# Token loop of a fused Mamba and mixture-of-experts layer: vector instructions with two SBUF operands take one from PSUM

**Profile.** One profiled execution on the slowest core, in us unless ns is written; L12 is line 12 of the kernel. 1 busy time (PEld: TensorE's weight loads), 2 busy tenths in 40 slices (PEclk: granted clock), 3 DMA queues, 4 the chain that ended last, 5 costly groups with the idle time before them and its releaser, 6 DMA issues.

```text
span 1461.8 us, 34395 instructions
## 1 busy us (share of the span) xinstructions
PE 1321.7 (90%) x11551; PEld 1109.1 (76%) x11551; DVE 1004.7 (69%) x2322; ACT 875.4 (60%) x1610; POOL 749.2 (51%) x848
## 2 busy tenths in 40 slices
PE   5976899898999898999969899999979999999996
PEld 5974677677777676777747677777759999999995
DVE  3765989899999999999825777644425555555553
ACT  2313578788887777887645444545535565655653
POOL 5002577777777777777720355100025565565653
PEclk9997999999999999999969999999989999999998
DMA  8975223333333331222131222233322233223231
GB/s 204 248 193 148 71 65 96 101 103 119 101 96 119 119 105 57 78 81 73 66 116 62 89 84 87 82 100 102 93 81 78 80 88 90 80 83 92 85 89 23
DMA packets 110134, 143.52 MB, mean 98 GB/s; under 512 B 11555, under 2 KB 89230, under 8 KB 109879
## 3 DMA queue, kind: packets, MB, share of 16 engines
q1 hardware_dynamic: 96936, 109.60, 24.8%
q0 software_dynamic: 12992, 32.28, 8.1%
q10 hardware_dynamic: 80, 0.00, 0.0%
HBM read 95.11 MB, written 48.45 MB: 98 GB/s over the span
## 4 chain that ended last, share of the span: by engine, by line
PE 55%; DVE 20%; issue 8%; DMA 7%; ACT 5%; POOL 3%; SPq 1%; DVEq 0%; POOLq 0%; ACTq 0%
PE ps L1847 12%; PE ps L1798 7%; PE ps L1647 5%; PE ps L1867 4%; PE ps L1869 4%; PE ps L1868 4%; DVE arena L1237 3%; PE ps L1669 3%; DMA arena<-in_L_ffn_W_dram 3%; PE ps L1679 2%; PE ps L1811 2%; DMA w_all<-in_x_dram 2%; PE ps L1813 2%; PE ps L1812 2%; DVE arena L1161 2%
## 5 line engine op out<-in xcount | busy, mean ns | idle before, releaser
L1537 DVE SCALAR_TENSOR_TENSOR arena<-arena,g_scale 128x512 f16<-128x512 f32 x159 | 119.3, 750 | 135.6 <-ACT arena L1021 135.6
L839 POOL DMA_INDIRECT arena<-ffn_rows,arena x106 | 109.5, 1033 | 187.6 <-issue 187.3
L1018 ACT ACTIVATE arena<-ps,inv_h 128x512 f32<-128x512 f32 x159 | 107.3, 675 | 155.6 <-PE ps L1847 155.6
L1847 PE MATMUL ps<-arena,w_all 128*128 128x256 f16 x1590 | 186.3, 275 | 1.9 <-DVE arena L1547 1.9
L1497 DVE SCALAR_TENSOR_TENSOR arena<-arena,g_scale 128x768 f16<-128x768 f32 (+1 forms) x90 | 92.8, 1039 | 128.8 <-ACT arena L1008 128.8
L1847 PEld LDWEIGHTS ps<-arena,w_all 128*128 x1590 | 154.9, 98 | 22.8 <-issue 2.3
L847 POOL DMA_INDIRECT out_dram<-arena x106 | 107.6, 1015 | 125.2 <-DVE arena L1553 106.9
L1005 ACT ACTIVATE arena<-ps,inv_h 128x768 f32<-128x768 f32 (+1 forms) x90 | 79.9, 888 | 148.6 <-PE ps L1798 148.6
L1798 PE MATMUL ps<-arena,w_all 128*128 128x384 f16 (+1 forms) x900 | 157.5, 328 | 11.1 <-DMA arena<-n_cols 11.1
L1867 PE MATMUL ps<-w_all,arena 128*128 x636 | 156.5, 246 | 1.0 <-DVE arena L1553 1.0
L1869 PE MATMUL ps<-w_all,arena 128*128 x636 | 156.5, 246 | 0.0
(11 more groups left out here) (287 smaller groups left out, 3428.1 us busy)
## 6 DMA issues: line engine op xcount, KB each, us to landing
ffn_rows<-arena SPq DMA_DIRECT2D x30, 576.0 KB, 3.6
arena<-in_txt_dram SPq DMA_DIRECT2D x128, 96.0 KB
arena<-in_L_ffn_W_dram SPq DMA_DIRECT2D x18, 576.0 KB, 6.0
w_all<-in_x_dram SPq DMA_DIRECT2D x16, 588.0 KB
n_cols<-arena SPq DMA_DIRECT2D x30, 288.0 KB, 3.2
arena<-n_cols SPq DMA_DIRECT2D x30, 288.0 KB, 3.1
ffn_rows<-arena SPq DMA_DIRECT2D x29, 289.5 KB, 2.7
arena<-ffn_rows SPq DMA_DIRECT2D x29, 288.0 KB, 2.9
```

Of the source, the lines that this page charges most:

```text
L1537: dve.scalar_tensor_tensor(g_lo[t.par][:, cs, :], g32[i].rearrange("p (c t) -> p c t", c=2), g_scale[:, 0:1], g_hi[t.par][:, cs, :], ALU.m ...
L1847: last = nc.tensor.matmul(o, W[0:n, bass.ds(e, 1), c * P:(c + 1) * P], r, start=m == 0, stop=m == 4)
```

**Starting point.**

| | before |
|---|---|
| median, lowest and highest of three runs, us | 1464.6, 1459.97, 1465.11 |
| the profiled execution's own time; its span, us | 1463.54; 1461.8 |
| granted TensorE clock, mean | 0.961 |
| busy, us: PE, DVE, ACT, POOL | 1321.7, 1004.7, 875.4, 749.2 |
| the product `G_m` of the 30 groups starts, us | 148.3 first, 724.3 last |
| DVE's share of the chain that ended last | 20% |
| PE's share of the chain that ended last | 55% |

**Task.**

```python
zxbcdt = x_t @ W_in                       # z 384, x 384, B 64, C 64, dt 6
xBC = silu(xBC * w_last + conv_b)
dt = softplus(dt + dt_bias);  dA = exp(dt * A)
h = h * dA + (dt * x) outer B
y = einsum(h, C) + D * x
y = y * silu(z)
y = y * rsqrt(mean(y * y) + EPS) * norm_w
out = y @ W_out                           # added to the residual; then layer norm,
# softmax over 9 experts, gelu(x W1 + b1) W2 + b2 of expert 0 and of the best one, mixed
```

**Modification.**

`a_` (dt times A) is no longer formed: the product of A and the causal counts is made once ahead of the loop (`A_causal`), `dts` is computed a second time into bank 1, and `decay_in` is the product of these two. The exponential stays in bank 6, where DVE reads it. The sum of y and D x is written back to its bank, and the gated product reads it there. G goes to bank 0 rather than 7. W1B's low half moves from the step's start to its end. Waits follow the new places.

```diff
-        dtv, nabs, u_, den, rec, s_, w_, ser, relu, dts, a_ = [ar.take(SH) for _ in range(11)]
+        dtv, nabs, u_, den, rec, s_, w_, ser, relu, dts = [ar.take(SH) for _ in range(10)]
+        A_causal = ar.take(HEADS * TIMES)
...
+        G_BANK = 0
+        DTS_BANK, DTS_COL = 1, 400
+        EXP_BANK = 6
...
@@ ACT, step
                 if valid(prv):
                     at_least(act, L_mm, prv.n + 1)
-                    at_least(act, M_v, prv.n)
-                    at_least(act, M_g, 2 * prv.n)
-                    act.activation(decay, ps[:, 6, 0:GT * HEADS * TIMES], ACT.Exp).then_inc(E_done, 1)
+                    exps = ps[:, EXP_BANK, 0:GT * HEADS * TIMES]
+                    act.activation(exps, exps, ACT.Exp).then_inc(E_done, 1)
...
@@ DVE, ahead of the loop
+                ch.link(dve.tensor_tensor(A_causal.rearrange("p (h j) -> p h j", h=HEADS), neg_A[:, :].unsqueeze(2).to_broadcast([P, HEADS, TIMES]),
+                                          causal16[:, :].unsqueeze(1).to_broadcast([P, HEADS, TIMES]), ALU.mult))
...
@@ DVE, step
-                        at_least(dve, t2_mm, 3 * prv.n)
-                        at_least(dve, sq_done, 3 * prv.n)
-                    dve.tensor_tensor(y[:, k, :], ps[:, Y_BANK[k], 0:384], xD[:, k, :], ALU.add).then_inc(y1_done, 1)
+                    dve.tensor_tensor(ps[:, Y_BANK[k], 0:384], ps[:, Y_BANK[k], 0:384], xD[:, k, :], ALU.add).then_inc(y1_done, 1)
...
-                    dve.scalar_tensor_tensor(y[:, k, :], y[:, k, :], inv_in2[:, 0:1], zs[prv.par][:, k, :], ALU.mult, ALU.mult).then_inc(y2_done, 1)
+                    if k == 0:
+                        at_least(dve, t2_mm, 3 * prv.n)
+                        at_least(dve, sq_done, 3 * prv.n)
+                    dve.scalar_tensor_tensor(y[:, k, :], ps[:, Y_BANK[k], 0:384], inv_in2[:, 0:1], zs[prv.par][:, k, :], ALU.mult, ALU.mult).then_inc(y2_done, 1)
...
-                    dve.tensor_tensor(decay.rearrange("p (s j) -> p s j", j=TIMES), decay.rearrange("p (s j) -> p s j", j=TIMES),
+                    at_least(dve, M_v, prv.n)
+                    at_least(dve, M_g, 2 * prv.n)
+                    dve.tensor_tensor(decay.rearrange("p (s j) -> p s j", j=TIMES), ps[:, EXP_BANK, 0:SH * TIMES].rearrange("p (s j) -> p s j", j=TIMES),
                                       dts.unsqueeze(2).to_broadcast([P, SH, TIMES]), ALU.mult).then_inc(dec_done, 1)
...
                 if e is not None:
                     dve.wait_ge(cv_hi, e + 1)
-                    dve.scalar_tensor_tensor(W1B[:, e, :], stage[:, 0:D_FF], scale[:, 2:3], W1A[:, e, :], ALU.mult, ALU.subtract)
...
                 if dt_on:
-                    cd.sync()
-                    cd.step(dve.tensor_tensor(a_.rearrange("p (k h) -> p k h", k=GT), dts.rearrange("p (k h) -> p k h", k=GT),
-                                              neg_A[:, :].unsqueeze(1).to_broadcast([P, GT, HEADS]), ALU.mult))
+                    if valid(nxt):
+                        at_least(dve, t1_ev, 3 * (nxt.n + 1))
+                    if valid(p3):
+                        at_least(dve, t3_ev, 3 * (p3.n + 1))
+                    if valid(pp):
+                        at_least(dve, h2_done, 3 * (pp.n + 1))
+                    dts_ps = ps[:, DTS_BANK, DTS_COL:DTS_COL + SH]
+                    cd.step(dve.scalar_tensor_tensor(dts_ps, ser, 2.0, relu, ALU.mult, ALU.add))
...
-                    dve.tensor_tensor(decay_in.rearrange("p (s j) -> p s j", j=TIMES),
-                                      a_.unsqueeze(2).to_broadcast([P, SH, TIMES]),
-                                      causal16[:, :].unsqueeze(1).to_broadcast([P, SH, TIMES]), ALU.mult).then_inc(dec_in_done, 1)
+                    dve.tensor_tensor(decay_in.rearrange("p (k h j) -> p k h j", k=GT, h=HEADS),
+                                      dts_ps.rearrange("p (k h) -> p k h", k=GT).unsqueeze(3).to_broadcast([P, GT, HEADS, TIMES]),
+                                      A_causal.rearrange("p (h j) -> p h j", h=HEADS).unsqueeze(1).to_broadcast([P, GT, HEADS, TIMES]),
+                                      ALU.mult).then_inc(dec_in_done, 1)
...
-                    dve.tensor_tensor(G_m, ps[:, 7, 0:384].rearrange("p (k t) -> p k t", k=GT),
+                    dve.tensor_tensor(G_m, ps[:, G_BANK, 0:384].rearrange("p (k t) -> p k t", k=GT),
                                       causal_s[:, :].unsqueeze(1).to_broadcast([P, GT, P]), ALU.mult).then_inc(Gm_done, 1)
                 if e is not None:
+                    dve.scalar_tensor_tensor(W1B[:, e, :], stage[:, 0:D_FF], scale[:, 2:3], W1A[:, e, :], ALU.mult, ALU.subtract)
                     dve.scalar_tensor_tensor(W2lo[:, e].rearrange("p c d -> p (c d)"), stage[:, 2 * D_FF:STAGE], scale[:, 3:4],
...
@@ PE, y_tile
-                        at_least(pe, E_done, prv.n + 1)
+                        at_least(pe, dec_done, prv.n + 1)
...
-                        at_least(pe, y1_done, 3 * prv.n + 1)
+                        at_least(pe, y2_done, 3 * prv.n + 1)
@@ PE, heads_out
+                        if O_BANK[k] == G_BANK and valid(prv):
+                            at_least(pe, Gm_done, prv.n + 1)
@@ PE, turn_y
-                    at_least(pe, y2_done, 3 * prv.n + k + 1)
-                    if k == 0:
-                        at_least(pe, y1_done, 3 * prv.n + 2)
+                    at_least(pe, y2_done, 3 * prv.n + max(k + 1, 2))
@@ PE, C and B's product
-                    if valid(prv):
-                        at_least(pe, y1_done, 3 * (prv.n + 1))
+                    if valid(nxt):
+                        at_least(pe, t1_ev, 3 * (nxt.n + 1))
+                    if valid(p3):
+                        at_least(pe, t3_ev, 3 * (p3.n + 1))
...
-                        last = nc.tensor.matmul(ps[:, 7, k * P:(k + 1) * P], Bs[par][:, k * P:(k + 1) * P], Cs[par][:, k * P:(k + 1) * P],
+                        last = nc.tensor.matmul(ps[:, G_BANK, k * P:(k + 1) * P], Bs[par][:, k * P:(k + 1) * P], Cs[par][:, k * P:(k + 1) * P],
```

More of the change, by code:

```diff
@@ L444, in build_kernel @@
         N_SMALL_LOADS = 21
-        PREP_V = 17
+        PREP_V = 18
         MX_FIRST, MX_V = 8, 14
@@ L448, in build_kernel @@
         SC_ROUTER, SC_ALL = 18, 29
-        DT_LINKS = 7 + LOG1P_TERMS - 1
+        DT_LINKS = 8 + LOG1P_TERMS - 2
         RT_COUNT, RT_SLOT = 16, 35
```

**Outcome.** Faster: a run takes 2.3% less time than it did.

The changed kernel takes 1431.6 us, the median of four runs (1430.7 to 1434.4), where the kernel before took 1464.9 in the same comparison: a ratio of 0.9774, 95% interval 0.9759 to 0.9789. That is 33 us. The profiled execution took 1434.4 us, with a span of 1432.7 us.

What follows compares the result with a forecast made beforehand. DVE gates the token loop with PE nearly full: DVE loses 72 us (58 plus 14), but PE's idle caps the gain at 46 (about 41 plus 5); 70% of that, 33 us, gives 1432 us, range 1414 to 1453.

Steps and rivals of the forecast that it cites:

- DVE gates, PE is close behind, and becomes the limit.: Token loop: DVE busy 37.44 of 40 us, PE 36.15 at 380 to 420 us; PE limits once DVE is relieved.
- The excess is a wait for a way into SBUF shared with GpSimd.: Slow two-SBUF-operand DVE instructions beside GpSimd tensor work, e.g. 794 ns against 549; an operand in a bank avoids the wait.
- DVE loses 72 us.: DVE over the loop: 1.9 us a step, 58 us over 30 steps, plus 14 us from W1B over nine.
- 3 x 0.25: Three gated products per step, 0.25 us off DVE each, from 794 ns against the equally wide sum's 549.
- The 18-column product was put at 0.6: 18-column product, 802 ns: 0.6 us off DVE per step, with 0.2 staying for writing dts again.
- decay_in (1069 to 458): decay_in's product, 1069 ns against 458 for another of 288 columns: 0.6 us off DVE per step.
- PE's idle is a ceiling of 46 us; 70% of it.: PE idle in the loop, about 41 us plus about 5, caps the gain at 46; 70% taken, 33 us.
- a little more: PE's clock of 0.96 in the late stretch leaves a little gain beyond the 46 us ceiling; no size given.
- W1B's 14 us: W1B's low half, from 2.65 to about 1.1 us on DVE, 14 us over nine.
- The rival: W1B ahead of the decay product holds up GpSimd's matrices and PE.: W1B's low half delays matrices, then PE, 1 us in nine steps; 1470 us; within 0.5% 0.09, slower 0.04.
- The other half of the rival, a dearer sum: Vector work on a bank, above all the sum written back, takes as long as before; same 1470 us, same chances.
- The new waits: Short: C and B's product behind bank 0 copies, output heads' third bank behind G_m, decay product behind W1B at step's end.

**Why the prediction came true, and which of its steps did not.**

The main cause of the 33 us gained is that VectorE instructions with two SBUF operands no longer wait for GpSimd's running instruction, at two places of the step where TensorE stands behind them. The first is W1B's low half at the start of the nine odd steps (those that make an expert's low halves): putting it back there in the changed kernel costs 18 us (1451.6 us, a ratio to the kernel before of 0.9897 where the changed kernel has 0.9774). Given an operand in a bank near that place it costs nothing (0.9776). The second is the gated product at the end of each step: reading y from SBUF again costs 12 us (1446.8 us, ratio 0.9858). Together that is 30 of the 33 us, each figure taken from the ratios. The rest was not taken apart: no run here undoes the move of C and B's product to bank 0 or the exponential's stay in its bank alone, and the sum of three costs need not close exactly.

- **"DVE gates, PE is close behind, and becomes the limit."** It held in the main. DVE gated at the two places above and not as a whole, since 11 us put back on it elsewhere cost nothing. PE was busy 36.15 of 40 us at 380 to 420 us and is busy 38.15 now. In an even step with the low half at the start PE is busy 17.96 of 17.96 us and is the limit. The changed kernel's 18.8 us stand 0.9 above that, and in its odd steps PE is still idle for 1.15 us (busy 17.67 of 18.82).

- **"The excess is a wait for a way into SBUF shared with GpSimd."** That it is a wait for GpSimd, and that an operand in PSUM ends it, is shown; that the two meet on a way into SBUF is the reading of it. Without GpSimd's products x times D, and no change to VectorE's code, the gated product fell from 794 to 612 ns on average, the 18-column product from 802 to 172 and decay_in from 1069 to 459. With an operand in a bank, W1B's low half took 1.01 us beside GpSimd's matrices, where it took 2.65 with both in SBUF. The Trainium skill's page "SBUF — State Buffer", section "SBUF: two separate sides", states an exclusive lock between a VectorE instruction with two SBUF inputs and a GpSimd instruction that reads SBUF, held for the whole instruction by whichever starts first; these numbers agree. One pair of instructions does not fit it, and there the measurement holds: beside a GpSimd instruction of three columns that had just started, W1B's low half at the step's end took no longer (1.00 us, see the last part).

- **"DVE loses 72 us."** This step missed: VectorE's busy time went from 1004.7 to 951.6, 53 us. Term by term, for a step: the gated products were put at 3 x 0.25 and gave 3 x 0.19 (794 to 602 ns). The 549 ns of the sum of y and D x, a different operation, were the wrong bound, as the product takes 0.56 to 0.62 us when it waits for nobody, from either memory; it was the third one of a step that waited (1.29 us), and in some steps the first a little (0.70 to 0.80). The 18-column product was put at 0.6 and gave 0.41, since writing dts a second time takes 393 ns and not 200: both its inputs lie in SBUF, and it waits too. The old product takes 387 ns in the same place once the gated product ahead of it is short, so even that 0.41 belongs to the gated product. The product that makes the router's weights, 195 ns before, now takes 431: in most steps it has come to stand against the last of GpSimd's products x times D (0.67 us, and 0.16 where that has ended). decay_in (1069 to 458) and W1B (2648 to 1002) came as forecast.

- **"PE's idle is a ceiling of 46 us; 70% of it."** The number came out, 33 us forecast and 33 measured, and that is luck in part. The 70% had no working, and the gain is not all idle: from step 4 to 29 the loop lost 33.2 us, of which 19.2 came off TensorE's idle time (39.2 to 20.0) and 14.1 off its busy time (477.7 to 463.7); the nine odd steps had a clock of 0.92 to 0.95 before and have 1.00 after. Half of the idle time came back where 70% was forecast, and the busy time, of which the forecast had only "a little more", made up the difference. The forecast also spread the gain evenly over the steps. But 28.2 us of it lie in the nine odd steps, 1.1 in the nine even ones and 4.0 in the last eight. Nor is a microsecond of VectorE worth the same everywhere. Undoing one part at a time put 14 us back on VectorE for W1B and cost 18 (965.9 against 951.6 busy), 24 for the gated products and cost 12 (975.7), and 11 for decay_in and cost nothing measurable (962.4; ratio 0.9776 with decay_in made from SBUF).

- **Why W1B's 14 us cost 18, and what the clock has to do with it.** Before, TensorE's clock fell in the odd steps. In one of them TensorE had stood idle 1.87 us ahead of its transposes; the stretch behind, to 523.70 us, runs at 1.00 and the next at 0.53, near 1.2 GHz. The first of the transposes, with the idle time ahead of it, and that second stretch in the kernel before:

```profile
521.78 0.22 PE L1630 MATMUL ps<-ident_h,arena 128*128 128x128 f16 x1 [1.87 <-DVE arena L1285]
```

```profile
523.70:526.90 3.20, 3.20 (x11) 1.55 (x10) 3.02 (x9) 0.84 (x3) 2.42 (x6) 0.53 0.41 105
```

The matmuls of the projection in that second stretch (64 output partitions, 384 columns) average 376 ns between 380 and 540 us, and 325 to 332 in the changed kernel, where an odd and an even step both have a clock of 1.00. But a slower matmul there lengthens nothing while TensorE has idle time to fill. In the changed kernel with the low half back at the start, with the same stall in each, one odd step has a clock of 1.00 and another of 0.92, and they last 21.39 and 21.38 us; the even step from 521.00 us, where TensorE is never idle, lasts 19.66 us at a clock of 0.95 where the others last 17.96 at 1.00:

```profile
342.20:363.59 21.39, 17.74 (x143) 13.92 (x142) 18.84 (x53) 17.07 (x39) 14.84 (x19) 1.00 0.21 69
381.56:402.94 21.38, 19.24 (x143) 14.85 (x142) 18.84 (x52) 17.03 (x39) 14.83 (x19) 0.92 0.21 69
521.00:540.66 19.66, 19.66 (x153) 15.50 (x151) 16.55 (x52) 15.50 (x35) 13.70 (x20) 0.95 0.51 145
```

So there the idle time, and not the clock, is what the wait costs. A usual pair of steps lasts 39.34 us with the low half back at the start and 37.66 in the changed kernel, and the 1.68 between them are the instruction's own 1.64 (2.65 to 1.00 us). Nine such pairs make 15 of the 18.5 us by which the two loops differ; the one slow even step adds 1.7. The rest was not taken apart, and no run holds the clock and moves the wait.

- **The rival: W1B ahead of the decay product holds up GpSimd's matrices and PE.** That mechanism is real, only smaller than the gain. With the low half at the start an even step takes 17.96 us, at the end 18.82. Summed over the loop, the move takes the nine odd steps from 192.3 to 169.2 us and the nine even ones from 163.7 up to 168.8: 23 us won and 5 given back, as much as the 18 of the timed runs. Moved alone in the kernel before, it took the odd steps from 197.4 to 176.4 us and the even ones up from 169.9 to 174.4, for a gain of 15 us. The other half of the rival, a dearer sum because it is written to a bank, did not happen: 549 ns before, 556 after.

- **The new waits** on the copies out of bank 0 and on G_m, forecast to be short: TensorE's waits from 220 to 560 us in the changed kernel list neither. Its longest ones there are 7.5 us for GpSimd's low parts, 5.3 for the gate of B and C, and 3.3 for a copy of y.

**What to carry to other kernels.**

A VectorE instruction that takes far longer than its columns ask, with two SBUF operands and a GpSimd instruction under way, is likely to be waiting; compare it with one of its own kind that has no such neighbour, not with a different operation. Giving it one operand from PSUM removed the wait in each of the three instructions where it was tried here (the gated product, decay_in's, W1B's low half), but pays only where another engine stands right behind it, so rank such instructions by who waits for them and not by their excess. Moving it away from the neighbour worked as well, at the price of whatever it then stands in front of.

**What the runs showed of the hardware.**

The operand in a bank makes nothing faster by itself: the gated product takes 602 ns on average from a bank and 612 from SBUF with GpSimd's products out of the way, and W1B's low half 1.01 us at the start from a bank and 1.00 at the end from SBUF. The wait goes both ways. GpSimd's product of x and D, 965 ns before, takes 838 now, and one low part (L775, 192 columns, 0.54 us alone) took 1.25 us when W1B's low half stood in its way. But not every GpSimd instruction is waited for. At the step's end W1B's low half, with two SBUF operands, runs beside a power of three columns (L765) that started just before it. It takes 1.00 us in all nine steps, and the power 0.88, as it does in steps where no low half is made; why these two let each other pass no run shows:

```profile
508.06 0.88 POOL L765 TENSOR_TENSOR arena<-arena,minus_half 128x3 f32<-128x3 f32 x1
508.11 1.00 DVE L1381 SCALAR_TENSOR_TENSOR w_all<-arena,scale,w_all 128x768 f16<-128x768 f32 x1
```

Even the smallest VectorE instruction waits for the larger ones: 18 columns took 0.80 us beside GpSimd and 0.17 without, and the router's 3 columns 0.67 us in one step against 0.16 in the next. In the first of these, GpSimd's products x times D end at 507.70 us and the weights at 507.72; in the second they have ended at 526.09, before the weights start. The two in the changed kernel's timeline:

```profile
507.05 0.67 DVE L1373 SCALAR_TENSOR_TENSOR weights<-routes,arena 128x3 f32<-128x3 f32 x1
...
526.37 0.16 DVE L1373 SCALAR_TENSOR_TENSOR weights<-routes,arena 128x3 f32<-128x3 f32 x1
```
